# Decoder layer on eight cores: order of output tiles, decodings and ScalarE copies in the attention heads

## The diff under test

TensorE: in heads 4, 8 and 12 the first output tile goes ahead of the contexts, as it did in heads 13 and 14. ScalarE: the four normalisations of `xe` are done there, one in each of heads 8 to 11, and in heads 13 and 14 the copies of output and feed-forward weights go behind those of probabilities, queries and keys. VectorE: the 16 chunks are decoded in heads 1 to 12 instead of 1 to 14, two of them in heads 4, 6, 8 and 10, and a head's second chunk is separated ahead of the rotation.

```diff
--- before.py
+++ after.py
@@ -84,8 +84,7 @@
 UNITS += [(NF - 1, 2)]
 
 
-DECODED = {s: (s - 1,) for s in range(1, 11)}
-DECODED.update({11: (10, 11), 12: (12, 13), 13: (14,), 14: (15,)})
+DECODED = {1: (0,), 2: (1,), 3: (2,), 4: (3, 4), 5: (5,), 6: (6, 7), 7: (8,), 8: (9, 10), 9: (11,), 10: (12, 13), 11: (14,), 12: (15,)}
 
 
 def nth_unit(chunk, w):
@@ -537,13 +536,14 @@
                 transpose_probs(s)
                 if s in VALUES:
                     values(*VALUES[s])
-                elif s > 0:
+                if s > 0 and s % G == 0 or s not in VALUES:
                     output_tile(s - 1, 0, s)
-                contexts(s)
-                if s > 0:
-                    if s in VALUES:
-                        output_tile(s - 1, 0, s)
+                    contexts(s)
                     output_tile(s - 1, 1, s)
+                else:
+                    contexts(s)
+                    for t in range(QT if s > 0 else 0):
+                        output_tile(s - 1, t, s)
 
 
 
@@ -739,6 +739,10 @@
                 hi_of_value_weights(1, c)
             copy_values(0, 2)
 
+            def cross_normalise(t):
+                act.wait_ge(s_cinv, 1)
+                act.activation(xe[:, t, :], xe[:, t, :], ACT.Copy, scale=cross_inv[:, t:t + 1]).then_inc(s_cnorm, 1)
+
             def copy_turned(c):
                 act.wait_ge(s_ct, c + 1)
                 copy(turned_matrix[:, :, c, :], bank[TURNED_BANKS[c]][:, :].rearrange("p (a n) -> p a n", a=2), s_ca)
@@ -750,9 +754,8 @@
                 normalise(s)
                 if s + 2 < H:
                     hi_of_query_key_weights(s + 2)
-                hi_of_output_weights(s + 2)
-                if s in FIRST_WEIGHTS:
-                    hi_of_ffn(0, FIRST_WEIGHTS.index(s))
+                if s in VALUES:
+                    hi_of_output_weights(s + 2)
                 if s > 0 and (s - 1) // G + 2 < NG:
                     hi_of_value_weights((s - 1) // G + 2, (s - 1) % G)
                 copy_probs(s)
@@ -760,6 +763,11 @@
                 hi_of_qk(s + 1, 0)
                 if s in VALUES:
                     copy_values(*VALUES[s])
+                else:
+                    hi_of_output_weights(s + 2)
+                    hi_of_ffn(0, FIRST_WEIGHTS.index(s))
+                if s // TT == 2:
+                    cross_normalise(s % TT)
 
             def hi_of_last_context(t):
                 act.wait_ge(s_pv, H + t)
@@ -999,6 +1007,8 @@
                 if s in FIRST_WEIGHTS:
                     weights(0, FIRST_WEIGHTS.index(s))
                 inverse_sums(s)
+                for d in DECODED.get(s, ())[1:]:
+                    separate(d)
                 if s == 0:
                     lo_of_values(0, TT - 2)
                 if s + 1 < H:
@@ -1013,12 +1023,7 @@
                     lo_of_qk(s + 1, 0)
                     if s in VALUES:
                         lo_of_values(*VALUES[s])
-                if s == 1:
-                    dve.wait_ge(s_cinv, 1)
-                    for t in range(TT):
-                        dve.tensor_scalar(xe[:, t, :], xe[:, t, :], cross_inv[:, t:t + 1], None, ALU.mult).then_inc(s_cnorm, 1)
                 for d in DECODED.get(s, ())[1:]:
-                    separate(d)
                     combine(d)
 
             def lo_of_last_context(t):
```

## The program it belongs to

```python
x = x + attn(layernorm(x))        # x: (4, 512, 512), 16 heads of 128, causal, rotary q and k
x = x + xattn(layernorm(x), ctx)  # layernorm(x) @ softmax((ctx Wq + bq) (ctx Wk + bk)^T)^T
x = x + ffn(layernorm(x))         # 4096 wide; weights as 4-bit codes, a scale for 32 of them
# attn, for every head:
scores = einsum('bhqd,bhkd->bhqk', rope(x @ Wq), rope(x @ Wk)) / sqrt(128)
ctx = softmax(where(causal, -1e30, scores)) @ (x @ Wv)
out = ctx @ Wo                    # summed over the heads
# ffn:
out = (gelu(x @ Wg.T) * (x @ Wu.T)) @ Wd.T
```

## Baseline

| what | before |
|---|---|
| median of three runs (lowest, highest) | 396.55 us (383.84, 398.52) |
| the profiled execution, its own time | 383.34 us |
| its span on the slowest core (core 1) | 381.5 us |
| busy: TensorE, VectorE, ScalarE, GpSimd | 351.3, 313.3, 197.1, 84.1 us |
| span of the attention heads in the trace | from about 40 to 226 us |
| TensorE busy between 100 and 120 us | 20.00 us |
| TensorE busy between 200 and 220 us | 15.13 us |
| decoding of one chunk on VectorE, five operations | 0.54, 0.35, 0.55, 0.56, 0.55 us |
| one normalisation of xe on VectorE, of four | 0.476 us (median) |

### Profiler output for the unedited kernel

One profiled execution on the slowest core, in us unless ns is written; L12 is line 12 of the kernel. 1 busy time (PEld: TensorE's weight loads), 2 busy tenths in 40 slices (PEclk: granted clock), 3 DMA queues, 4 the chain that ended last, 5 costly groups with the idle time before them and its releaser, 6 DMA issues.

```text
span 381.5 us, 5896 instructions; the slowest of 8 cores (374.4 to 381.5 us)
## 1 busy us (share of the span) xinstructions
PE 351.3 (92%) x2114; PEld 305.5 (80%) x2114; DVE 313.3 (82%) x625; ACT 197.1 (52%) x345; POOL 84.1 (22%) x55
## 2 busy tenths in 40 slices
PE   6479977999999999998998789889999999999996
PEld 4158866888788878887786578889999999999994
DVE  0897759788798886889898848899999999999923
ACT  0436735766556765555654761545554554554520
POOL 0222905543255542233305520000000000000000
PEclk9969999999999999999999989999999999999999
DMA  5981574223433212455010000001000011000001
GB/s 126 295 234 49 99 217 127 71 73 126 131 105 103 79 47 86 124 168 145 2 47 28 27 3 0 29 27 57 27 29 30 27 36 49 29 27 2 0 2 55
DMA packets 13852, 28.03 MB, mean 73 GB/s; under 512 B 1664, under 2 KB 4480, under 8 KB 13824
## 3 DMA queue, kind: packets, MB, share of 16 engines
q1 hardware_dynamic: 13824, 27.66, 24.5%
HBM read 27.13 MB, written 0.52 MB: 72 GB/s over the span
## 4 chain that ended last, share of the span: by engine, by line
PE 69%; DVE 15%; issue 5%; DMA 4%; ACT 4%; POOL 1%; SPq 1%; DVEq 0%; ACTq 0%
PE bank L384 19%; PE bank L386 19%; PE bank L385 19%; DMA packed<-codes_in 2%; DMA x<-x_in 2%; PE bank L483 2%; PE bank L443 2%; DVE ln_tmp L837 1%; POOL wv_lo L348 1%; PE bank L464 1%; DVE w_lo L953 1%; PE bank L465 1%; DVE w_f L947 1%; DVE xn L846 1%; PE bank L467 1%
## 5 line engine op out<-in xcount | busy, mean ns | idle before, releaser
L384 PE MATMUL bank<-xT,w_hi 128*128 128x256 f32 x252 | 70.6, 280 | 0.0
L386 PE MATMUL bank<-xT,w_lo 128*128 128x256 f32 x252 | 70.4, 279 | 0.0
L385 PE MATMUL bank<-xT,w_hi 128*128 128x256 f32 x252 | 70.3, 279 | 0.0
L348 POOL TENSOR_TENSOR wh_lo<-wqk_raw,wh_hi 128x1024 fp32r<-128x1024 f32 x16 | 38.7, 2421 | 112.0 <-ACT wh_hi L644 112.0
L644 ACT ACTIVATE w_hi<-w_f 128x1024 fp32r<-128x1024 f32 x48 | 50.5, 1057 | 22.7 <-DVE w_f L947 11.4
L953 DVE TENSOR_TENSOR w_lo<-w_f,w_hi 128x1024 fp32r<-128x1024 f32 x45 | 53.7, 1218 | 1.8 <-ACT w_hi L644 1.8
L384 PEld LDWEIGHTS bank<-xT,w_hi 128*128 128x128 f32 x252 | 47.3, 188 | 0.5
L385 PEld LDWEIGHTS bank<-xT,w_hi 128*128 128x128 f32 x252 | 47.1, 187 | 0.5
L386 PEld LDWEIGHTS bank<-xT,w_lo 128*128 128x128 f32 x252 | 47.4, 188 | 0.0
L384 PE MATMUL bank<-xT,wh_hi 128*128 128x256 f32 (+1 forms) x128 | 43.3, 338 | 0.1
L386 PE MATMUL bank<-xT,wh_lo 128*128 128x256 f32 (+1 forms) x128 | 43.0, 336 | 0.0
(11 more groups left out here) (120 smaller groups left out, 789.2 us busy)
## 6 DMA issues: line engine op xcount, KB each, us to landing
wqk_raw<-wqk_in SPq DMA_DIRECT2D x16, 512.0 KB, 3.7
wv_raw<-wv_in SPq DMA_DIRECT2D x16, 256.0 KB, 5.4
wo_raw<-wo_in SPq DMA_DIRECT2D x16, 256.0 KB, 3.6
scales_gu<-scales_gu_in SPq DMA_DIRECT2D x16, 256.0 KB, 3.1
packed<-codes_in SPq DMA_DIRECT2D x16, 192.0 KB, 3.9
cx<-ctx_in SPq DMA_DIRECT2D x2, 256.0 KB, 3.3
x<-x_in SPq DMA_DIRECT2D x2, 256.0 KB, 7.9
x_others<-x_in SPq DMA_DIRECT2D x2, 256.0 KB, 8.3
```

Of the source, the lines that this page charges most:

```text
L348: pool.tensor_tensor(dst, src, hi.bitcast(F32), ALU.subtract).then_inc(done, 1)
L384: pe.matmul(dst, hi, rhi, start=first, stop=False)
L385: pe.matmul(dst, hi, rlo, start=False, stop=False)
L386: return pe.matmul(dst, lo, rhi, start=False, stop=last)
```

## Measured

Faster: a run takes 0.57% less time than it did.

| | before | after |
|---|---|---|
| median of five runs (lowest, highest) | 385.15 us (382.37, 398.52) | 381.01 us (380.73, 381.61) |
| ratio after / before, 95% interval | | 0.9943 (0.9918 to 0.9967) |
| profiled execution, its own time | 383.34 us | 380.81 us |
| its span on the slowest core | 381.5 us (core 1) | 379.0 us (core 3) |

The kernel became 0.6% faster.

What follows compares the result with a forecast made beforehand. TensorE was taken to set the pace in the head loop. Gains of 4.3 us less losses of 1.6 and 0.2 us gave 2.5 us saved of 383.5, so 381 us, range 377 to 396 us.

Steps and rivals of the forecast that it cites:

- The normalisation leaves VectorE: Head 1: TensorE's wait for c_lo (low part of contexts) behind four VectorE normalisations goes away, 1.8 us gained.
- Fewer decodings in heads 11 and 12: Heads 11 and 12 decode once or not after the scores: about 1.5 us gained, with the idle time that follows.
- Output tile ahead of the contexts in heads 4, 8 and 12: The tile covers 0.7 us of TensorE's waiting in each head; about half returns as wait for c_lo: 1.0 us gained.
- Double decodings in heads 4, 6, 8 and 10: Two chunks per head add about 2.5 us on VectorE, partly into idle time; 0.4 us charged each, 1.6 us lost.
- In heads 13 and 14 the waits only move: Contexts start up to 1.4 us earlier, but weight copies stand before c_hi, so the 1.78 us wait moves: 0.2 us lost.
- Nothing changes after head 14: Stretch from the scores of head 15 on: the prediction gave it no term, so no gain or loss.

## Looking back

### Why the time was right and two of its steps were not

The forecast was 381 us, 2.5 us less than before; measured were 381.01 us and 0.57% less, 2.2 us. The main cause of the gain is VectorE's list of work: the normalisation of the cross attention moved off it in head 1 (2.0 us of that head's step, from its first scores to those of the next), and the double decodings moved out of heads 11 and 12, where they held up the scores (1.3 us). With the normalisation put back alone the kernel ran at 1.0046 (1.0015 to 1.0077) of the kernel before, and with the decoding put back alone at 1.0032 (1.0001 to 1.0062), instead of 0.9943. Both are more than those steps: with the normalisation put back the clock fell in head 14 on six of eight cores, which was not isolated, and with the decoding put back head 14 became 1.3 us longer. The reason why the gain is no larger is the copy order on ScalarE in the last heads: with that order alone put back, the changed kernel ran at 0.9875 (0.9811 to 0.9939) of the kernel before.

- *The normalisation leaves VectorE: 1.8 us.* Right. With it put back, the step of head 1 was 2.0 us longer on cores that wait equally long for the first codes (1.6 us where these come early). The forecast read it from the one wait of 1.8 us for c_lo, the low part of the contexts, behind four operations. On core 1 before, these took 2.60 us, where they take 1.7 us if none of them starts during a subtraction of GpSimd.
- *Fewer decodings in heads 11 and 12: 1.5 us.* Right. With the old decoding their steps are 12.38 and 12.32 us, with the new 11.24 and 12.14 us: 1.3 us.
- *Output tile ahead of the contexts in heads 4, 8 and 12: 1.0 us.* The mechanism was right, part of the covered wait does come back at c_lo; the size was too large. Half of 0.7 us was to stay in each head, and 0.2 us stays. The heads after them lose 0.1 us each, and 0.3 us is left.
- *Double decodings in heads 4, 6, 8 and 10: 1.6 us lost.* Too large. Only heads 6 and 7 are longer by it, 0.22 and 0.07 us. VectorE's idle time before the rotation and before c_lo took up nearly all of 2.5 us.
- *In heads 13 and 14 the waits only move: 0.2 us lost.* This step failed, though its net was right: steps of 11.14 and 10.96 us became 11.13 and 11.09 us. It charged the copies ahead of c_hi (the high part, which c_lo and the next scores need), but credited nothing for the decoding that leaves these heads. That is worth 0.86 and 0.89 us, seen with the old copy order, at 10.28 and 10.07 us. The new copy order then costs 0.85 and 1.02 us. What looked like one change without effect is a gain and a loss of the same size. The forecast had c_hi at 203.6 us for 203.35 us and took this as the whole story; c_hi did start as late as before, 10.15 us after the first scores of head 13 in both kernels, but with the decoding gone and the old copy order it starts at 9.29 us.
- *Nothing changes after head 14.* Not in the sum, and wrong. From the scores of head 15 to the first feed-forward matmul, the median over the cores went from 25.05 to 26.46 us and the mean from 25.65 to 26.57 us. The late copies hand GpSimd its subtractions later, and the last one falls together with VectorE's scaling of feed-forward weights in head 15. This operation takes 2.11 to 2.26 us instead of 1.22 us on all eight cores. The sums of the softmax wait behind it on VectorE, and TensorE's wait for the last probabilities grows with it, from 1.28 to 2.31 us on a core where the clock fell only later. With the old copy order the operation takes 1.22 us and the stretch 25.04 us on seven of eight cores. The part of the clock did not grow: before, three of eight cores paid 1.6 us for a fall in this stretch, 0.6 us on the mean, and after, the mean is 0.5 us above the 26.05 us of the four shortest.

With the measured terms the sum is 2.0 + 1.3 + 0.3 - 0.3 - 0.1 - 0.9 = 2.3 us, the last term from the means over the cores. The measured 0.57% are 2.2 us. That the total came so close is in part luck: the gains were put 0.7 us too high and the loss in heads 4 to 10 1.3 us too high, and 0.9 us of loss after head 14 was not in the sum.

The Trainium skill, "SBUF — State Buffer", section "SBUF: two separate sides", says that VectorE and GpSimd share one pair of ports. A VectorE operation wants it when it has two inputs in SBUF (against a GpSimd operation that reads SBUF) or runs in a mode that uses two ports; whichever of the two starts first then holds the pair for its whole instruction, and the other fully blocks. The trace agrees: the scaling reads two tiles, began 0.15 us after GpSimd's subtraction and ended 1.08 us after it, near its own 1.22 us.

### What to carry to other kernels

Where a change has two parts in the same stretch, price each by itself: a net of zero hid a gain of 1.75 us and a loss of 1.87 us, and the fastest kernel measured makes one part alone, less decoding with the old copy order. A copy that nobody waits for belongs where its engine would wait anyway (here, for the rotation), not behind that wait and ahead of a copy on the critical path. When ScalarE's copies are moved, look also at who reads them: GpSimd's work moved with them, onto an operation of VectorE, and cost up to 1.0 us more.

### What the runs showed of the hardware

- Some VectorE operations are held until a GpSimd operation under way is done, and show it as a longer duration and not as idle time. The scaling of weights, 1.22 us alone, became 1.72, 1.98 or 2.26 us, and each time ended 1.08 us after GpSimd. A decoding operation of 0.35 us became 1.86 us and ended 0.2 us after GpSimd.
- Others are not held. Over the eight cores of the changed kernel, the 128x256 operation of the rotation that adds the turned half to a bank takes 0.42 us whether it starts during a GpSimd operation (103 times) or not (17 times), while the decoding operation that combines two tiles in SBUF takes 0.91 us during one (24 times) and 0.55 us otherwise.
- The granted clock fell to 0.50, that is 1.2 of 2.4 GHz, in the last heads. Before, three of eight cores fell in the last stretch, where TensorE had stood still for 1.8, 1.0 and 1.3 us in heads 13, 14 and 15. After, all eight fell, six of them within 1.4 us of the last scores, ahead of which it had twice stood still for 1.9 us. With these two waits filled by matmuls, four fell, after a wait of 1.8 us in the last head; with the old copy order and no wait over 1.3 us, one. What brings a fall about was not isolated.
- A fall in the middle of the last stretch cost 1.6 us before and where matmuls filled the waits, and 1.2 to 1.3 us in the changed kernel. On four cores of the changed kernel the clock was back at 1.00 4.5 us after the last scores; that fall cost nothing that shows, since the slower matmuls ended within a wait. On two cores it was back only after 8.2 us, and the stretch was 0.8 to 0.9 us longer. The Trainium skill, "TensorE: Matmul & The Clock Gate", section "What's actually happening", says that a gate passes all or half of the pulses by how busy TensorE has been; the granted 1.00 and 0.50 agree, and so does the kernel in which matmuls filled the waits and no core fell until six microseconds after the last scores.
- One fp32 matmul of the 128x128 identity stands as two records in the trace: twelve of them are 24 records and 2.84 us. A count of records is not a count of matmuls.
